# A new interleaving order of scores, exponentials and value products in three-fold attention, and a moved row transfer

**Trace summary.** One profiled execution on the slowest core, in us unless ns is written; L12 is line 12 of the kernel. 1 busy time (PEld: TensorE's weight loads), 2 busy tenths in 40 slices (PEclk: granted clock), 3 DMA queues, 4 the chain that ended last, 5 costly groups with the idle time before them and its releaser, 6 DMA issues.

```text
span 893.1 us, 17209 instructions
## 1 busy us (share of the span) xinstructions
PE 832.3 (93%) x6146; PEld 434.4 (49%) x6146; DVE 717.1 (80%) x1335; ACT 566.8 (63%) x1152; POOL 248.5 (28%) x460
## 2 busy tenths in 40 slices
PE   3986876999999999999999999999999999999978
PEld 2753565754444444444444444444444444444446
DVE  1289303568999999999999999999999998899346
ACT  3154521147787777877777777787777777677731
POOL 6324210011333332333323233332331222312110
PEclk8899998999999999999999999999999999999989
DMA  8285899424675556765576655667545674450012
GB/s 276 92 279 132 228 194 215 151 30 69 96 114 86 84 85 91 112 90 84 86 100 99 96 84 85 97 96 106 83 82 83 99 104 69 80 83 3 14 36 82
DMA packets 54332, 93.22 MB, mean 104 GB/s; under 512 B 13268, under 2 KB 39144, under 8 KB 51944
## 3 DMA queue, kind: packets, MB, share of 16 engines
q1 hardware_dynamic: 47592, 73.26, 48.9%
q0 software_dynamic: 4032, 14.68, 6.0%
q10 hardware_dynamic: 2624, 4.19, 1.4%
HBM read 70.53 MB, written 18.87 MB: 100 GB/s over the span
## 4 chain that ended last, share of the span: by engine, by line
PE 83%; DMA 5%; ACT 4%; DVE 4%; issue 2%; SPq 1%; POOL 0%; ACTq 0%; DVEq 0%; POOLq 0%
PE ps L1043 23%; PE ps L1028 22%; PE ps L1012 21%; PE ps L950 6%; PE ps L1015 5%; PE ps L1079 3%; DMA work<-in_L_ffn_w 2%; DMA qst<-mrow 1%; PE ps L935 1%; DVE qst L751 1%; ACT work L671 1%; ACT qst L622 1%; DVE hn L728 1%; PE ps L1052 1%; PE ps L992 1%
## 5 line engine op out<-in xcount | busy, mean ns | idle before, releaser
L803 DVE TENSOR_REDUCE mx<-ps 128x1 f32<-128x512 f32 (+3 forms) x912 | 536.3, 650 | 49.1 <-PE ps L1015 29.7
L671 ACT ACTIVATE work<-ps 128x512 f32<-128x512 f32 (+1 forms) x960 | 478.2, 556 | 150.1 <-PE ps L1028 133.1
L1012 PE MATMUL ps<-kst,qst 96*128 96x512 bf16 (+3 forms) x1152 | 320.0, 327 | 0.0
L1028 PE MATMUL ps<-qst,kst 99*128 99x512 bf16 (+3 forms) x1152 | 305.7, 327 | 6.5 <-DMA qst<-mrow 3.1
L1043 PE MATMUL ps<-work,vst 128*32 128x512 f32 (+3 forms) x2304 | 220.8, 493 | 0.7 <-POOL work L568 0.7
L568 POOL TENSOR_SCALAR_AFFINE_SELECT work<-work 128x512 f32<-128x512 f32 x192 | 124.2, 647 | 247.1 <-ACT work L671 245.1
L1028 PEld LDWEIGHTS ps<-qst,kst 99*128 99x128 bf16 x1152 | 99.6, 97 | 131.6 <-ACT work L671 51.8
L1012 PEld LDWEIGHTS ps<-kst,qst 96*128 96x128 bf16 x1152 | 112.5, 98 | 90.1 <-DVE mx L803 38.6
L1015 PE MATMUL ps<-mask_r,mask_l 128*128 128x128 bf16 x768 | 147.0, 220 | 0.0
L1043 PEld LDWEIGHTS ps<-work,vst 128*32 128x32 f32 x2304 | 57.6, 109 | 103.9 <-ACT work L671 48.8
L1015 PEld LDWEIGHTS ps<-mask_r,mask_l 128*128 128x128 bf16 x768 | 75.5, 98 | 31.2 <-issue 0.3
(11 more groups left out here) (88 smaller groups left out, 464.0 us busy)
## 6 DMA issues: line engine op xcount, KB each, us to landing
qst<-q_parts SPq DMA_DIRECT2D x144, 128.0 KB, 6.7
kst<-k_parts SPq DMA_DIRECT2D x144, 128.0 KB, 7.1
work<-in_L_ffn_w POOLq DMA_DIRECT2D x12, 1024.0 KB, 12.3
vst<-v_ones SPq DMA_DIRECT2D x24, 512.0 KB, 10.9
q_parts<-qT SPq DMA_DIRECT2D x64, 96.0 KB, 2.0
work<-in_L_ffn_w ACTq DMA_DIRECT2D x4, 1024.0 KB, 8.6
v_ones<-vt SPq DMA_DIRECT2D x16, 256.0 KB, 3.7
q_parts<-qst SPq DMA_DIRECT2D x16, 192.0 KB, 2.8
```

Source lines behind the costliest of these rows:

```text
L671: act.activation(dst, src, ACT.Exp).then_inc(key_used, 1)
L803: dve.tensor_reduce(mx[:, heads[0]:heads[-1] + 1, i, half], src, AX.X, ALU.max).then_inc(nat_used, 1)
L1012: last = pe.matmul(o, qst[0:KS, s.u, q0:q0 + P], kst[0:KS, s.u, S * a + k0:S * a + k0 + w], start=True, stop=not diag)
L1028: last = pe.matmul(ps[:, ST_BANK + unit % ST_RING, x_h * w:(x_h + 1) * w], kst[0:KM, s.u, S * a + P * j:S * a + P * (j + 1)], qst[0:KM, s. ...
```

**Starting point.**

| what | value |
|---|---|
| median of three runs | 894.88 us (893.68 to 900.52) |
| the profiled execution | 894.88 us, span 893.1 us |
| busy over the span | PE 832.3, DVE 717.1, ACT 566.8, POOL 248.5 us |
| busy from 235 to 860 us (625 us, 23 steps) | PE 617.07, DVE 574.66, ACT 470.28, POOL 187.75 us |
| granted TensorE clock from 235 to 860 us | 1.00 |
| chain that ended last | PE 83%, DMA 5%, ACT 4%, DVE 4%, issue 2% |

**Computes.**

```python
h = take(L0_tok_W, x)                       # [2, 1024, 256]
q, k, v = split(layernorm(h) @ Wqkv.T + b)  # 16 heads of 16
context = q
for _ in range(3):                          # the same k and v each round
    scores = einsum('bthd,bshd->bhts', context, k * 0.25) + mask   # causal
    context = einsum('bhts,bshd->bthd', softmax(scores), v)
h = h + context @ out_w.T + out_b
h = h + sum over 8 experts of (layernorm(h) @ w1[e]) @ w2[e]
```

**Modification.** A new ORDER, read by all engines, and in SyncE's step the rows of the next step's first maxima are sent behind the context instead of ahead of it.

```diff
 ORDER = """
-    B A A B A B A A B B V ctx0 V copy1 max1 B
-    A B A A ctx1 B A B B V B A B A A B
-    B B V V V B copy0 A B B A A A B parts0 B
-    A A B V A B A B B A A B hi A B A
-    B rest A V A max0 B A B A A mid B B low A
-    A B A V B A B A B A B A A qt0 B A
-    B B parts1 V V qt1 V B
+    A A B B A A B B B A A B max1 V V A
+    B B A copy1 B ctx0 A B A ctx1 B A A B V V
+    hi A B B B A A rest B V V copy0 A A B B
+    A mid A B A B A B A low parts0 B A B qt0 B
+    B A A V V B A A A B qt1 B A B A B
+    A B A max0 B A B V V B B A A A B B
+    B A A B V V B parts1
 """
@@ SyncE, step
                     load(s.add(2))
-                if has_next:
-                    max_to_stack(s.add(1), 0)
                 if has_ctx:
                     c = s.add(-1)
                     at = c.n % BG
...
                     sp.sem_inc(scratch[c.u], 16 * (CWRITES - QWRITES))
+                if has_next:
+                    max_to_stack(s.add(1), 0)
```

**After the run.** Run time went up by 3.9%.

The changed kernel takes 931.53 us (median of 4 runs, 930.67 to 933.23) where the kernel before takes 895.67 us in the same set: ratio 1.0394, 95% interval 1.035 to 1.044. It is 36 us slower; 881 us was forecast.

The account below looks back on a forecast made before the run. It took TensorE, busy 617 of 625 us in attention, as the bound. From 894.9 us it took 5.8 (fewer blocks) and 9.1 (row waits), giving 880.0, and added 1 us for small waits: 881 us, range 865 to 898.

Parts of the forecast that it names:

- The change alters only the order of the work: Attention stage, 235 to 860 us: same instructions, so only time in which TensorE is held or slow can change.
- Seven blocks of value products become six: Each attention step: one block fewer saves 0.24 us of switching from scores to values, 5.8 us over 24 steps.
- TensorE's waits for the rows of maxima that SyncE sends into `qst` go away: TensorE's waits for these rows to land, 6.0 + 3.1 us, were expected to vanish wholly: 9.1 us gained.
- SyncE's transfers of the context and of the rows get out of each other's way: Last eight steps: context goes out earlier, so row transfers no longer stand behind its 4.96 us of issue; within the 9.1 us.
- The maxima split on GpSimd could come too late at the turn: Second split, behind the step's last mask: 0.7 us a step, 17 us, about 906 us; slower by over 1% had chance 0.13.
- Shorter value blocks starve the readers less, longer blocks of scores (A for VectorE, B for ScalarE) do the opposite: VectorE and ScalarE in attention: two opposite effects set against each other, unpriced, with 1 us added for new small waits.
- The value blocks get shorter, two products instead of three: Value products in each step: all become pairs, which should starve VectorE and ScalarE less; no size of its own.

**Why the prediction was wrong.**

The main cause: in the new order VectorE and ScalarE, which read the scores out of seven PSUM banks, do not free them in time, and TensorE waits. With both readers shortened to about 0.6 of their time the changed kernel takes 886.3 us instead of 931.5; the kernel before, with the same shortening, 894.2 instead of 897.4. The order itself makes the difference of 45 against 3 us, as no engine has more work.

Step by step:

- The change alters only the order of the work, so it can only win or lose time in which TensorE is held or runs slow: right as a frame. TensorE, busy 617 of 625 us, had almost no idle time left to win. But this bounded the gain only; the loss has no such bound.
- Seven blocks of value products become six, 0.24 us each, 5.8 us gained: right. With the readers shortened a step takes 27.24 instead of 27.51 us, 0.27 us less, 6.2 us over 23 steps.
- TensorE's waits for the rows of maxima that SyncE sends into `qst` go away, 9.1 us gained: they went, but the term was too large. The changed kernel's list of waits has none between 240 and 840 us. But the 9.1 us were the waits of the weight loads (6.0 us) and of the matmuls (3.1 us) added up, and these are the same waits twice: at 474.03 us, in the kernel before, a weight load started after a wait of 0.92 us, and in the same moment its matmul after one of 0.58 us. Together the two gains should have been 14.9 us; with short readers the new order was only 8.0 us the faster, which leaves about 2 us for the rows.
- SyncE's transfers of the context and of the rows get out of each other's way: nothing to be measured in the whole. With SyncE's old order put back the changed kernel takes 934.3 us (930.7 to 933.2 with the new one).
- The maxima split on GpSimd could come too late at the turn, 17 us, given as the one danger: it did not happen. TensorE's turn of the maxima (L1052) waited for GpSimd 0.7 us in all. (The 906 us named for it do not add up either: 881, 17 and 5.8 us make 904.)
- Shorter value blocks starve the readers less, longer blocks of scores (A for VectorE, B for ScalarE) do the opposite, and the two were set against each other, with 1 us for small waits: this is the step that failed. It was the only step about the readers, and it came to nothing in the sum without being priced. The readers cost the new order 45 us and the old one 3, so the term is some 42 us. In a full step (one of the 16 in which the context is split) VectorE is busy 26.57 of 27.50 us, which leaves it 0.93 us. In the new order it runs dry in three of the six pairs of value products, 0.8 to 0.9 us each, 2.55 us in all, and a step grows to 29.3 us. In between, its units and its own words come denser than it can read, and as at most four banks can wait for it, TensorE waits with them.
- The value blocks get shorter, two products instead of three: true of the two blocks of three, but it left out the four single products that became pairs, and what stood beside the long block. In the kernel before, the block of three (2.50 us) had VectorE's two transposes of the context (1.23 and 0.70 us) beside it; the new order puts them between A units. With the value products alone moved to six pairs in the kernel before, it took 912.2 against 897.4 us: 15 us lost, although a block was saved.

How the 36 us divide is only partly known. Pairs alone cost the old order 15 us; evening the runs of A and B in the changed kernel gives back 9 us (922.9 us); SyncE nothing. The other 12 us or so, if these shares add up, which no run shows, would lie in the new places of the pairs and of the small words (`copy`, `ctx`, `hi`, `qt0`, `qt1`). The trace has signs of it (ScalarE's `hi` copy waits 15 times for VectorE's division, 24.9 us in all, and the exponentials behind it in the list wait too), but they were not moved alone, so this part is argued, not shown.

Nor is it one of the readers. VectorE alone shortened gives 920.7 us, ScalarE alone 921.1, both 886.3: with either at full length most of the 45 us stays. In the chain of waits ScalarE's share rises from 6.2 to 16.3% when VectorE is shortened, VectorE's from 11.5 to 34.7% when ScalarE is. Free time against dry time is therefore not the whole reckoning: ScalarE is busy only 20.28 of 29.31 us in a step and holds TensorE all the same, and in the last eight steps, where VectorE had some 2.3 us free before the change (busy 153.61 of 167.20 us in six of them), a step still grows from 27.5 to 29.15 us. Which runs of B overfill ScalarE's three banks was not tried by itself.

**What to carry to other kernels.**

Where an engine at 99% feeds readers at 97% and 77% (VectorE 26.57 and ScalarE 21.30 of 27.50 us) through a ring of few banks, reordering has little to win and much to lose. Price the readers' free time in a full step and not on average over the stage (here 0.93 us, not 2.2), against each stretch in which they get nothing (here 0.8 to 0.9 us, three times a step), and put the readers' own work into those stretches. Do not add the waits of weight loads to those of their matmuls. To test such an order, shorten all readers at once: it separates the cost within the feeding engine (here a gain of 8 us) from what the readers hold up (here 45 us). A single reader shortened misleads, as the other takes its place. The busy share of the feeding engine hardly shows the loss (93 to 92%); its share of the chain of waits does (83 to 68%), as a sign and not as a size: with the runs of A and B made even the kernel is 9 us faster and that share is 48%.

**What the runs showed of the hardware.**

- On TensorE, going from bf16 scores to f32 value products on narrower tiles and back costs about 0.25 us a block, an estimate: 0.24 by the durations in the chain of waits (three products of 1,408 columns in 2.50 us, one of 512 in 1.00, and 0.32 instead of 0.22 us for the score behind), 0.27 as the difference of two steps with short readers, 27.51 and 27.24 us, whose orders have seven and six such blocks and differ in other places too.
- A reduce over 128x512 from PSUM is drawn with 0.65 to 0.68 us, but in an unbroken row one comes every 0.59 us or so (8 in 4.84 us, the last drawn with its full 0.68); an exponential of 128x512 is drawn with about 0.60 us and comes every 0.49 us (7 in 3.54 us, the last in full). For the demand on a reader the spacing in a row is the number to take.
- The rings cannot be made deeper here without taking a bank from another: three banks for B, four for A and one for the values are all eight. The Trainium skill, "PSUM — Partial Sum Buffer", section "PSUM: the matmul accumulator", gives 8 banks of 2 KiB a partition; the kernel's tile of 8 x 512 f32 is that size, and no run here tried another split.
